# Block-sparse attention and experts: routing gates moved to later blocks, ScalarE takes the keys' high part and copies values first

## The edit

For the batches in the steady part (b at least 1, with a next batch): ScalarE writes the high part of the keys' projection (a_k_high), which VectorE did; VectorE does the rest (a_k_low) and the small product qk in block 3. ScalarE copies the split of the next batch's rows and the values' projection ahead of the block's own copies. The block-sum product stands in block 5 on TensorE, right behind the projections' place. On TensorE o_rows comes right behind the shift, and on VectorE ahead of the next batch's work. The logits go from block 1 to block 6 and their exponential from block 2 to block 7; the gates go from block 4 to block 7; their transpose goes from block 6 to step 6 of the burst, and its copy from block 7 to behind c_rows. In a_select two instructions become one.

```diff
@@ -200,7 +200,7 @@
         q_placed = [sem(f"q_placed{g}") for g in range(2)]
         scored, blockmaxed, shifted, exped, weighted_done = (
             sem(n) for n in ("scored", "blockmaxed", "shifted", "exped", "weighted_done"))
-        o_copied, o_turned, att_done = sem("o_copied"), sem("o_turned"), sem("att_done")
+        o_copied, o_turned, att_done, k_high = sem("o_copied"), sem("o_turned"), sem("att_done"), sem("k_high")
         mean2_done, rstd2_done, xn2_done, split_hi, split_lo = (
             sem(n) for n in ("mean2_done", "rstd2_done", "xn2_done", "split_hi", "split_lo"))
         logits_less, gexp_done, up_full, gelued = (
@@ -239,7 +239,7 @@
         def stages(b):
 
 
-            return (2, 0, 1, 3) if b == 0 else (2, 3, 4, 4)
+            return (2, 0, 1, 3) if b == 0 else (2, 3, 4, 5)
 
         def taken(b):
 
@@ -462,6 +462,7 @@
             begin(0)
             pe.wait_ge(dve_set, IDN16)
             for b in range(B):
+                ahead = b >= 1 and b + 1 < B
                 for m in range(M):
                     if m >= 1 and b >= 2:
                         weighted(b, m - 1)
@@ -480,33 +481,33 @@
                         c_columns(b - 1)
                     if b >= 1 and m == 1:
                         c_route(b - 1, (2, 3))
+                    if m in (2, 4, 6):
+                        o_rows(b, (m - 2) // 2)
                     if m in (3, 5, 7):
                         o_columns(b, (m - 3) // 2)
                     if m in (4, 6):
                         o_project(b, (m - 4) // 2)
-                    if b >= 1 and b + 1 < B and m in stages(b)[:3]:
+                    if ahead and m in stages(b)[:3]:
                         project(b + 1, "qkv"[stages(b).index(m)])
+                    if ahead and m == stages(b)[3]:
+                        a_products(b + 1)
                     if b >= 2 and not edge:
                         c_down(b - 2, 2 * m)
-                    if b >= 1 and b + 1 < B and m == 1:
+                    if ahead and m == 1:
                         a_columns(b + 1)
-                    if m in (2, 4, 6):
-                        o_rows(b, (m - 2) // 2)
                     if b >= 2:
                         c_down(b - 2, 2 * m + 1)
                     if m + 1 < M:
                         values(b, m + 1)
                     if b >= 1 and m == 0:
                         c_route(b - 1, (0, 1))
-                    if b + 1 < B:
-                        if b == 0 and m in stages(b)[:3]:
+                    if b == 0:
+                        if m in stages(b)[:3]:
                             project(b + 1, "qkv"[stages(b).index(m)])
                         if m == stages(b)[3]:
                             a_products(b + 1)
-                    if b == 0 and m >= 5:
-                        (bias_out, bias_sum, bias_columns)[m - 5]()
-                    if b >= 1 and m == 6:
-                        c_gates(b - 1)
+                        if m >= 5:
+                            (bias_out, bias_sum, bias_columns)[m - 5]()
                 weighted(b, M - 1)
                 o_project(b, T - 2)
                 for k in range(UPS):
@@ -518,6 +519,8 @@
                         o_columns(b, T - 1)
                     if k == 5:
                         o_project(b, T - 1)
+                    if k == 6 and b >= 1:
+                        c_gates(b - 1)
                     if k == 8 and b >= 2:
                         c_turn(b - 2)
                     if k == (UP_SPREAD if b >= 1 else 0) and b + 1 < B:
@@ -601,6 +604,13 @@
                 v.wait_ge(dve_step, step(v.tensor_copy(qhi, a_ps[:])))
                 v.tensor_tensor(qlo, a_ps[:], qhi.bitcast(F32), ALU.subtract).then_inc(bank_a.free, 1)
 
+            def a_k_low(b):
+                st, kview = stage[b % 2], block_ap(a_ps[:])
+                v.wait_ge(k_high, b - 1)
+                total = step(v.tensor_reduce(ksum[:], kview, AXX, ALU.add))
+                v.tensor_tensor(st[:, :, :, 1], kview, st[:, :, :, 0].bitcast(F32), ALU.subtract).then_inc(bank_a.free, 1)
+                return total
+
             def a_k(b, bank="a"):
                 j, (of, src) = b % 2, banks[bank]
                 st, kview = stage[j], block_ap(src[:])
@@ -623,10 +633,9 @@
             def a_select(b):
                 j = b % 2
                 v.wait_ge(bank_a.full, bank_a.at["products", b])
-                v.tensor_scalar(crow[:].rearrange("p m n -> p (m n)"), a_ps[:, 0:M * M], 1.0 / (BS * BS), SCALE,
-                                ALU.mult, ALU.mult).then_inc(bank_a.free, 1)
+                v.scalar_tensor_tensor(crow[:].rearrange("p m n -> p (m n)"), a_ps[:, 0:M * M], SCALE / (BS * BS),
+                                       mine_of[:].rearrange("p m n -> p (m n)"), ALU.mult, ALU.mult).then_inc(bank_a.free, 1)
                 v.wait_ge(bank_a.free, bank_a.at["products", b])
-                v.wait_ge(dve_step, step(v.tensor_tensor(crow[:], crow[:], mine_of[:], ALU.mult)))
                 v.wait_ge(dve_step, step(v.tensor_reduce(cown[:], crow[:].rearrange("p m n -> p n m"), AXX, ALU.add)))
                 v.wait_ge(dve_step, step(v.tensor_reduce(ctop[:], cown[:], AXX, ALU.max)))
                 v.wait_ge(dve_step, step(v.tensor_tensor(cties[:], cown[:], ctop[:].broadcast_to([P, M]), ALU.is_ge)))
@@ -829,33 +838,29 @@
                             bias_sum()
                     if b >= 1 and m == 1:
                         c_route(b - 1)
-                    if ahead and m == 4:
-                        a_qk(max(q_total, k_total))
                     if m + 1 < M:
                         block_max(b, m + 1)
                     if m in (4, 6):
                         o_project(b, (m - 4) // 2)
+                    if m in (2, 4, 6):
+                        o_rows(b, (m - 2) // 2)
                     if ahead and m == 0:
                         a_rows(b + 1)
-                    if b >= 1 and m == 1:
-                        ranked = c_logits(b - 1)
                     if ahead and m == 1:
                         a_columns(b + 1)
                     if ahead and m == 2:
                         q_total = a_q_sum(b + 1)
                         a_q_parts(b + 1)
                     if ahead and m == 3:
-                        k_total = a_k(b + 1)
-                    if m in (2, 4, 6):
-                        o_rows(b, (m - 2) // 2)
+                        k_total = a_k_low(b + 1)
+                        a_qk(max(q_total, k_total))
                     if ahead and m == 5:
                         tied = a_select(b + 1)
-                    if b >= 1 and m == 4:
-                        c_gates(b - 1, ranked)
                     if b >= 1 and m == 6:
+                        ranked = c_logits(b - 1)
                         c_split(b - 1)
                     if b >= 1 and m == 7:
-                        c_gates_turned(b - 1)
+                        c_gates(b - 1, ranked)
                     if b >= 2 and m % 2:
                         c_gated(b - 2, m // 2)
                     if b == 0 and m == 2:
@@ -871,6 +876,8 @@
                 if b == 0:
                     a_stats(b + 2)
                 c_rows(b)
+                if b >= 1:
+                    c_gates_turned(b - 1)
                 if b >= 2:
                     c_add(b - 2)
                 if b >= 1 and b + 1 < B:
@@ -911,6 +918,13 @@
                     act.wait_ge(own_in[j], 16 * times(b - 2, 2))
                 act.copy(stage[j][:, :, :, 2].bitcast(F32), block_ap(src[:])).then_inc(of.free, 1)
 
+            def a_k_high(b):
+                j = b % 2
+                act.wait_ge(bank_a.full, bank_a.at["k", b])
+                act.wait_ge(table_out[j], 16 * times(b - 2, 2))
+                act.wait_ge(own_in[j], 16 * times(b - 2, 2))
+                act.copy(stage[j][:, :, :, 0], block_ap(a_ps[:])).then_inc(k_high, 1)
+
             def values(b, m):
                 u = b * M + m
                 act.wait_ge(bank_v.full, bank_v.at["values", b, m])
@@ -980,17 +994,20 @@
                     shift_exp(b, m)
                     if b >= 1 and m == 0:
                         c_columns(b - 1)
+                    if b >= 1 and b + 1 < B and m == 1:
+                        a_columns(b + 1)
+                    if b >= 1 and b + 1 < B and m == stages(b)[1]:
+                        a_k_high(b + 1)
+                    if b >= 1 and b + 1 < B and m == stages(b)[2]:
+                        a_v(b + 1)
                     if m in (3, 5, 7):
                         o_columns(b, (m - 3) // 2)
                     if m + 1 < M:
                         values(b, m + 1)
-                    if b >= 1 and m == 2:
+                    if b >= 1 and m == 7:
                         c_logits(b - 1)
-                    if b + 1 < B:
-                        if b >= 1 and m == 1:
-                            a_columns(b + 1)
-                        if m == stages(b)[2]:
-                            a_v(b + 1)
```

(2 more changed lines are left out.)

## The program it belongs to

```python
def attention(x):                      # x: layernormed, B=16, N=512, M=8 blocks
    q, k, v = qkv(x)                   # 16 heads x 8
    c = einsum('bhmd,bhnd->bhmn', block_mean(q), block_mean(k)) * SCALE
    mask = (c >= top_1(c)) | eye(M)    # the best block and the own one
    p = softmax(where(repeat(mask), q @ k.T * SCALE, -inf))
    return (p @ v) @ proj_w.T + proj_b

def ffn(x):                            # 4 experts, top 2
    logits = x @ wr + br
    gates = softmax(top_k(logits, 2))
    h = gelu(x @ w1[e] + b1[e]); y = h @ w2[e] + b2[e]
    return sum(gates * (y_selected - c_selected + c_sum))

x = x + attention(layernorm(x))
x = x + ffn(layernorm(x))
```

## The kernel as it stood

| | |
|---|---|
| median of 3 runs | 947.48 us |
| profiled execution | 949.11 us, span 947.5 us |
| PE busy | 868.6 us (92%) |
| PE weight loads busy | 580.4 us (61%) |
| VectorE busy | 551.5 us (58%) |
| ScalarE busy | 455.2 us (48%) |
| GpSimd busy | 182.3 us (19%) |
| share of PE in the chain that ended last | 79% |
| PE busy in the stretch 400 to 455 us | 52.50 of 55.00 us, granted clock 1.00 |

### Its profile

One profiled execution on the slowest core, in us unless ns is written; L12 is line 12 of the kernel. 1 busy time (PEld: TensorE's weight loads), 2 busy tenths in 40 slices (PEclk: granted clock), 3 DMA queues, 4 the chain that ended last, 5 costly groups with the idle time before them and its releaser, 6 DMA issues.

```text
span 947.5 us, 24244 instructions
## 1 busy us (share of the span) xinstructions
PE 868.6 (92%) x9638; PEld 580.4 (61%) x9638; DVE 551.5 (58%) x1554; ACT 455.2 (48%) x740; POOL 182.3 (19%) x183
## 2 busy tenths in 40 slices
PE   3696898999999999999999999999999999999995
PEld 2475675656656565665656566665656666566652
DVE  7456647475665747566574756657475665736321
ACT  1332473735446373644637364463736446374641
POOL 5601111213021121302112130311203031111211
PEclk9798999999999999999999999999999999999998
DMA  7350432516243250625335062533506253350110
GB/s 207 102 145 21 128 119 77 163 26 183 73 142 114 80 163 23 183 73 146 108 83 172 12 183 73 146 110 90 167 13 180 73 146 98 92 155 3 57 56 13
DMA packets 96022, 99.40 MB, mean 105 GB/s; under 512 B 8969, under 2 KB 82705, under 8 KB 95905
## 3 DMA queue, kind: packets, MB, share of 16 engines
q1 hardware_dynamic: 93168, 85.09, 32.0%
q0 software_dynamic: 2544, 12.58, 4.2%
q10 hardware_dynamic: 192, 0.13, 0.1%
HBM read 48.10 MB, written 28.71 MB: 81 GB/s over the span
## 4 chain that ended last, share of the span: by engine, by line
PE 79%; ACT 7%; DVE 6%; issue 4%; SPq 2%; DMA 2%; POOL 1%; POOLq 0%; another core or an unknown queue 0%; DVEq 0%; ACTq 0%
PE y_ps L403 22%; PE s_ps L310 10%; PE o_ps L346 7%; PE s_ps L259 6%; PE s_ps L261 5%; PE s_ps L260 5%; PE s_ps L335 4%; ACT hid L962 4%; PE o_ps L353 3%; PE v_ps L326 2%; PE v_ps L365 2%; PE a_ps L376 2%; PE v_ps L319 2%; SPq L1135 2%; PE a_ps L268 2%
## 5 line engine op out<-in xcount | busy, mean ns | idle before, releaser
L403 PE MATMUL y_ps<-hid,w2s 128*128 128x512 f32 x480 | 241.5, 599 | 0.0
L926 ACT ACTIVATE prob<-s_ps 128x1024 f32<-128x1024 f32 x128 | 131.2, 1025 | 213.3 <-PE s_ps L335 211.9
L663 DVE TRANSPOSE_TENSOR_REDUCE rmax<-s_ps 128x16 bf16<-128x512 f32 x256 | 168.8, 700 | 84.6 <-PE s_ps L310 83.1
L962 ACT ACTIVATE hid<-s_ps,b1s 128x512 f32<-128x512 f32 x256 | 171.2, 688 | 35.4 <-PE s_ps L261 34.9
L310 PE MATMUL s_ps<-qdiag,kv 64*128 64x512 f32 x768 | 132.7, 450 | 2.6 <-DMA qdiag<-qpair 1.9
L1062 POOL TENSOR_TENSOR yT<-yT,gate_cols 128x512 f32<-128x512 f32 x48 | 61.7, 1285 | 314.4 <-DVE gate_cols L759 314.0
L259 PE MATMUL s_ps<-xnhi,w1hi 128*128 128x512 f32 x256 | 111.4, 435 | 1.5
L919 ACT COPY vaug<-v_ps 128x128 f32<-128x128 f32 x128 | 34.0, 266 | 162.0 <-PE v_ps L319 155.3
L672 DVE TENSOR_REDUCE nmax<-v_ps 128x64 bf16<-128x256 bf16 x128 | 54.1, 423 | 87.4 <-PE v_ps L326 87.3
L310 PEld LDWEIGHTS s_ps<-qdiag,kv 64*128 64x128 f32 x768 | 84.8, 252 | 29.1 <-ACT hid L962 10.6
L261 PE MATMUL s_ps<-xnhi,w1lo 128*128 128x512 f32 x256 | 100.9, 394 | 0.0
(11 more groups left out here) (149 smaller groups left out, 1076.6 us busy)
## 6 DMA issues: line engine op xcount, KB each, us to landing
gate_cols<-gates SPq DMA_DIRECT2D x64, 256.0 KB, 4.0
kv_table<-stage SPq DMA_DIRECT2D x16, 768.0 KB, 3.9
kv<-stage SPq DMA_DIRECT2D x16, 768.0 KB
kv_chosen<-selected SPq DMA_DIRECT2D x15, 768.0 KB, 5.1
kv<-kv_chosen SPq DMA_DIRECT2D x15, 768.0 KB, 4.9
qdiag<-qpair SPq DMA_DIRECT2D x504, 16.0 KB
xs<-in_x SPq DMA_DIRECT2D x16, 256.0 KB, 5.2
out_x<-x SPq DMA_DIRECT2D x16, 256.0 KB, 5.6
```

What stands on the lines that cost most here:

```text
L403: ins = pe.matmul(dst[:], w2s[:, n, :], hid[:, n, :], start=(c == 0), stop=(c == C - 1))
L663: v.tensor_reduce(rmax[m % 2][:, :, half * P // 2:half * P // 2 + HH].rearrange("p k h -> p h k"), s_ps[m % 2][:, half * N:(half + 1) * N] ...
L926: act.activation(prob[m % 2][:].rearrange("p h s -> p (h s)"), s_ps[m % 2][:], ACT.Exp, scale=SCALE).then_inc(exped, 1)
L962: act.activation(hid[:, k, :], up_ps[up_bank(k)], ACT.Gelu, bias=b1s[:, k:k + 1]).then_inc(gelued, 1)
```

## Forecast, written ahead of the run

TensorE was taken to bound the kernel, busy 52.5 of 55 us per batch. Three waits gone (15.2, 10.4, 5.5 us; 31 us) less 4 us given back made 27 us: 947.5 - 27 = 920 us, range 913 to 932.

## Timing with the edit

Change in run time: -3.9%.

The changed kernel takes 909.42 us (median of 4 runs, 907.23 to 911.03) against 947.51 us (4 runs, 944.78 to 947.82): a ratio of 0.9606, 95% interval 0.958 to 0.9632. The profiled executions are 41.9 us apart (span 947.5 to 905.6 us), both at a mean granted clock of 0.987.

What follows compares the result with a forecast made beforehand.

Steps and rivals of the forecast that it cites:

- three waits: TensorE waits once per batch, at the block-sum product, the shift and L346; all predicted to go, together 31.1 us.
- the third one: TensorE's wait at L346, named after vaug, until VectorE finishes normalizing the first pair; predicted to go, 5.5 us.
- the product's wait: Block-sum product (L288) behind ScalarE's copy of the values' projection, after the next block's values copy; to go, 15.2 us.
- The shift's wait: Shift (L335) behind VectorE's negated maximum, 0.8 us at block 2; to go by moved logits and earlier split, 10.4 us.
- The turned sums' wait: At L346, VectorE's normalizing of the first pair stood behind the query split; now ahead of it, saving 5.5 us.
- The give-back at block 4: Block 3 to 4: keys' high part on ScalarE, small qk product ahead of the maximum; charged 0.3 us x 14 = 4 us.
- The way to slower: qk keeps 1.20 us, late gates hold back last pairs, chosen keys late: 2.5 us per batch more, 952 us; slower 0.03.

## Review

### Why the forecast had the right mechanism and too small a gain

**The main cause.** The kernel is 38 us faster because three waits that stopped TensorE once per batch are gone. With all three put back and everything else left changed, the kernel took 948.85 us, 1.0014 (0.9999 to 1.0029) of the kernel before. One at a time, the batch grew by 1.33 us (values' projection copied late, with the product at its old place; 927.7 us), by 0.96 us (next rows' split copied late; 920.0 us) and by 0.72 us (finished sums turned late; 920.5 us). They add to 3.01 us, and together they lengthen it by 2.92 us. The change shortened the batch by 3.00 us, from 55.04 to 52.04 us; over the 13 batches from 2 to 14 that is 39.4 us in the two traces.

**Which waits fall: right.** The forecast named exactly these three, and said that each would go. The trace after shows none of them beyond one case of 0.5 us. The forecast also read the third one rightly: the wait of the weighted sum is named after ScalarE's copy of the values, but with the turning of finished sums alone put back the row names VectorE's division.

**Their size: the step that failed.** The forecast took the idle time of the matmul rows as what the three waits cost: 15.2 + 10.4 + 5.5 = 31.1 us, or 1.09 + 0.80 + 0.42 = 2.31 us per batch. The runs show 2.92 us per batch for the three together and 3.01 us one by one, 38 to 39 us in 13 batches. In the trace a matmul's row can end later than the next matmul starts: after the change the values' transpose starts at 413.81 with 0.27 us, and the weighted sum behind it starts at 414.01, 0.07 us before that end. An idle gap counted from the end of the row leaves this overlap out. A matmul that comes alone also takes its place less densely: the block-sum product (two matmuls) held 0.36 us up to the next start when it had waited, and 0.17 us when it stood in the stream (416.19 to 416.36). For the product's wait the two account for most of the difference: 1.09 + 0.07 + (0.36 - 0.17) = 1.35 us, against 1.33 to 1.39 us by which the batch grows with the late copy. The shift's wait read 0.80 us, and the batch grew by 0.96 us. The turned sums' wait read 0.42 us; the starts around it moved by 0.54 us, and the batch grew by 0.72 us. For these two the same reason is likely but was not taken apart.

The Trainium skill states both halves of this. Its page "Perfetto Trace Analysis", section "Tensor Engine Instruction (MATMUL, LD_WEIGHTS)", says that "the TE profile time is a model, not a measurement". Its page "TensorE: Matmul & The Clock Gate", section "Step-by-step: what each phase is for", says that in a stream the drain of one matmul hides behind the fill of the next, which a single one can't do. The trace agrees with both in direction, by the 0.07 us and the 0.36 against 0.17 us above.

The waits of the weight loads come closer, once the idle time that the loads have there anyway is taken off. For the product they read this in the kernel before, 100 to 860 us:

```profile
PEld a_ps L288 <- ACT stage L912: 22.0, 14, 1.6
```

and this with only the product's place put back, where in 13 of 14 batches nothing holds it up:

```profile
PEld a_ps L288 <- issue: 3.1, 13, 0.2
```

1.57 - 0.24 = 1.33 us per batch. For the shift they read this with only the split copied late:

```profile
PEld s_ps L335 <- DVE nmax L681: 32.0, 43, 1.2
```

and this in the changed kernel:

```profile
PEld s_ps L335 <- DVE nmax L681: 19.1, 44, 0.8
```

32.0 - 19.1 = 12.9 us, against 13 x 0.96 = 12.5 us.

**What bounded the kernel: half right.** The forecast said that TensorE bounds the kernel, busy for 52.5 of 55 us per batch; taken as TensorE's work, that leaves at most 2.5 us per batch to gain. The batch fell by 3.00 us. Over batches 2 to 14 the busy time fell from 683.1 to 674.9 us with the same 7751 matmuls and the same granted clock of 1.00, so a part of each stall had been booked as busy.

**Which part of the change removes the shift's wait: one of the two named.** The forecast named the moved logits and the earlier split together. With the logits alone put back the kernel took 911.6 us, and the interval to the shift of block 2 grew by 0.16 us. With ScalarE's copy alone put back it grew by 0.97 us, to 5.89 us, the same as before the change (5.88 us). The logits had run while VectorE would have waited for ScalarE anyway. In the same way the product's wait was to go by ScalarE's order and by the product's new place, and the new place was no cause: with it alone put back the kernel took 907.9 us, because the copy had ended 0.68 us before the transpose ahead of the product.

**The give-back at block 4: seen where forecast, too large.** The forecast charged 0.3 us per batch, 4 us in all, for the keys' high part on ScalarE and the small product qk ahead of the maximum; the interval to the shift of block 4 grew by 0.12 us, which is 1.6 us in 13 batches. No run put this part back alone, so its cause is read from the timeline. The changed kernel's timeline:

```profile
405.41 0.41 PE L335 MATMUL s_ps<-nmax,hone 64*128 64x64 bf16 x16
...
406.82 0.85 ACT L926 CAST stage<-a_ps 128x512 fp32r<-128x512 f32 x1
...
407.69 0.69 DVE L610 TENSOR_REDUCE ksum<-a_ps 128x8 f32<-128x512 f32 x1 [0.77 <-ACT stage L926]
...
409.08 0.21 DVE L629 TENSOR_TENSOR qk<-qsum,ksum 128x64 f32<-128x64 f32 x1
...
409.88 0.40 DVE L681 TENSOR_REDUCE nmax<-v_ps 128x64 bf16<-128x256 bf16 x1
...
410.34 0.41 PE L335 MATMUL s_ps<-nmax,hone 64*128 64x64 bf16 x16
```

ScalarE's cast of the keys' high part ends at 407.67 and VectorE goes on at 407.69; qk took 0.21 us, inside the estimate of 0.2 to 0.3 us. The negated maximum ended 4.87 us after the shift of block 3 (410.28 - 405.41), where it had ended 4.57 us after it (428.68 - 424.11 in the kernel before): the 0.3 us that were forecast. But the shift starts only 0.12 us later, so most of the delay did not reach TensorE; before, the shift had started 0.23 us after the maximum's end, and now it starts 0.06 us after it.

**The way to slower did not occur.** The gates waited for ScalarE's late exponential (VectorE idled 2.24 us for it) without holding TensorE, and the chosen keys were in time: TensorE has no row of waiting for them between 100 and 860 us. (Its price was also added up loosely: 2.5 us more in each of 14 batches on top of 920 us is 955 us, not 952.)

**What stays open.** Between the medians the gain is 38.1 us and between the profiled executions 41.9 us, of which batches 2 to 14 hold 39.4 us. Of the rest, 3.95 us lie ahead of the first shift, where only the execution before had a stop of 4.81 us, and batch 1 was 1.6 us longer after the change. Why TensorE stopped there, and whether other executions of the kernel before did, is not shown. The repeated runs of the changed kernel spread over 3.8 us; the two faster ones (907.23 and 908.42 us) had a mean granted clock of 0.987, the two slower ones (910.42 and 911.03 us) 0.980 and 0.981. What lowered it is not shown.

### What to carry to other kernels

Size a wait of TensorE by how much later the whole batch ends than one without the wait, or, before any run, by the weight loads' own wait less what they idle at such a place anyway; the idle time of the matmul rows gave 31 us where 38 to 39 us were to be had. Compare two traces over the batches that the change touches: here the spans differed by 2.5 us more than those. Before crediting a move, ask which of the things ahead of a wait ends last: work that runs while its engine would idle for something else costs almost nothing, and here the order of two copies on ScalarE was worth far more than a microsecond of VectorE work per batch. An engine that is 95% busy can still lose more than 5% of a batch, since a stalled pipeline books a part of its stall as busy.

### What the runs showed of the hardware

The small VectorE product qk (128 x 64 elements) took 1202 ns in the median of 16 before and 215 ns after, with the same operands. In 13 of the 16 before, it started 0.16 us after a GpSimd sum of 1.28 us on 128 x 512 elements and ended 0.08 us after it; the three without such a sum beside them took 211 to 226 ns. After, that sum starts 0.95 us later than qk. VectorE's maximum out of PSUM ran beside the same GpSimd sum without growing (0.42 us). Which shared part of the chip this is was not tried.
